# Window attention with GroupNorm on one core: where the last inverses are written, which queue loads what first, and where the moments stand on VectorE

**Profiler page.** How to read it: one execution, slowest core, us unless ns; L and a number is a source line. 1 busy time by engine, 2 the same in 40 slices (tenths; PEclk the granted TensorE clock), 3 DMA queues, 4 the chain that set the end, 5 groups by cost and what they waited for, 6 DMA issues and landing times.

```text
span 1424.1 us, 84387 instructions
## 1 busy us (share of the span) xinstructions
PE 1314.0 (92%) x36486; PEld 1165.8 (82%) x36486; DVE 1069.5 (75%) x2274; ACT 981.9 (69%) x1906; POOL 990.1 (70%) x1777
## 2 busy tenths in 40 slices
PE   0589999999999999999999999999999999999993
PEld 0477888888888888888888888888888888888873
DVE  7777877778777877778777887778777776666664
ACT  1577677777777777776777777767777767777650
...
DMA packets 90863, 113.08 MB, mean 79 GB/s; under 512 B 49581, under 2 KB 82509, under 8 KB 82991
## 3 DMA queue, kind: packets, MB, share of 16 engines
...
...
## 4 chain that ended last, share of the span: by engine, by line
PE 82%; DVE 9%; ACT 3%; issue 3%; DMA 1%; ACTq 0%; POOL 0%; SPq 0%; POOLq 0%; DVEq 0%
PE ps_a L765 13%; PE ps_b L765 13%; PE ps_q L765 13%; PE ps_k L765 12%; PE ps_a L798 10%; PE ps_s L811 9%; PE ps_s L825 5%; PE ps_k L902 3%; PE ps_q L863 3%; DVE neg_max L682 3%; ACT probs L505 2%; DVE stat L542 1%; DMA p<-in_proj_w 1%; DVE q_hi L723 1%; DVE newton L577 1%
## 5 line engine op out<-in xcount | busy, mean ns | idle before, releaser
L682 DVE TENSOR_REDUCE neg_max<-ps_s 77x16 bf16<-77x1232 f32 x256 | 369.7, 1444 | 126.4 <-PE ps_s L825 124.6
L434 POOL TENSOR_TENSOR oT_lo<-o,oT_hi 128x308 f16<-128x308 f32 x253 | 191.1, 755 | 271.3 <-ACT oT_hi L499 270.4
L505 ACT ACTIVATE probs<-ps_s,exp_shift,exp_scale 77x1232 f32<-77x1232 f32 x256 | 349.1, 1364 | 7.3 <-PE ps_s L811 6.1
L358 POOL TENSOR_TENSOR x_split<-x_norm,x_split 112x128 f16<-112x128 f32 (+1 forms) x496 | 205.0, 434 | 69.9 <-ACT x_split L483 69.6
L488 ACT ACTIVATE v_all<-ps_a 77x384 f32<-77x384 f32 x256 | 124.5, 486 | 183.5 <-PE ps_a L765 181.0
L415 POOL TENSOR_TENSOR o<-num,inv_all 128x308 f32<-128x308 f32 x256 | 216.3, 845 | 10.1 <-DMA inv_all<-den_dram 9.3
L765 PE MATMUL ps_a<-wv_hiA,xT 128*128 128x192 f16 x1024 | 210.7, 246 | 6.6 <-ACT num L471 4.2
L798 PE MATMUL ps_a<-probs,v_all 77*32 77x77 f32 x8192 | 194.5, 233 | 1.3 <-issue 1.3
L765 PE MATMUL ps_k<-xT,wqk_hiA 128*128 128x154 f16 x1024 | 189.8, 233 | 0.1
L701 DVE TENSOR_TENSOR k_lo<-ps_k,k_hi 128x308 f16<-128x308 f32 x256 | 123.1, 481 | 87.5 <-ACT k_hi L494 85.9
L765 PE MATMUL ps_b<-wp_hi,oT_hi 128*112 128x192 f16 x684 | 179.5, 262 | 8.1 <-DVE x_ring L688 6.9
...
## 6 DMA issues: line engine op xcount, KB each, us to landing
...
x_ring<-in_x SPq DMA_DIRECT2D x256, 115.5 KB
...
den<-num SPq DMA_DIRECT2D x253, 4.8 KB
den_dram<-inv SPq DMA_DIRECT2D x253, 4.8 KB
...
```

What stands on the lines that cost most here:

```text
L358: return nc.gpsimd.tensor_tensor(out, a, b, ALU.subtract)
L434: nc.gpsimd.tensor_tensor(oT_tokens(oT_lo, o), by_column(o32[o % 2]), oT_tokens(oT_hi, o), ALU.subtract).then_inc(pool_oT, 1)
L505: nc.scalar.activation(probs[i % 2][:, :, :].rearrange("p g (a n) -> p g a n", a=4), scores(), ACT.Exp, bias=exp_shift[0:TOK, :], scale=ex ...
L682: nc.vector.tensor_reduce(neg_max[:, :, :, HD:HD + 1].rearrange("p a g e -> p g (a e)"), scores(), AXIS.X, ALU.max, negate=True).then_inc( ...
```

**Old kernel.**

| what | us |
|---|---|
| median of 3 runs | 1426.45 (1424.04 to 1433.22) |
| the profiled execution: its time | 1425.9 |
| its span | 1424.1 |
| TensorE busy | 1314.0 (92%) |
| VectorE busy | 1069.5 (75%) |
| ScalarE busy | 981.9 (69%) |
| GpSimd busy | 990.1 (70%) |
| chain that ended last: TensorE / VectorE / ScalarE | 82% / 9% / 3% |
| first issue on SyncE's and ScalarE's queues | 0.7 |
| memset of bias_in on GpSimd | 0.58 |
| issue of the two bias transfers | 0.93 |
| issue of the four transfers of proj_w | 1.55 |
| last x_ring update ends | 1416.45 |

**Task.**

```python
x = x + attention(group_norm(x), qkv_w, qkv_b, proj_w, proj_b)
# group_norm: g = v.reshape(B, H, W, 32, 6); (g - mean(g)) / sqrt(var(g) + 1e-5), over H, W and the 6
qkv = xw @ qkv_w + qkv_b                       # xw: 512 windows x 77 x 192
attn = softmax(q @ k.T / sqrt(24))             # for each window and head
out = (attn @ v) @ proj_w + proj_b
```

**Change tried.** Three edits. The inverses of pairs 253 to 255 are written to the raw weights' tiles wA, wB and bias_in, without the wait for GpSimd, and the small reciprocal of the slot comes ahead of them. At the start x for the statistics is issued on SyncE's queue behind the weights, bias and proj_w on ScalarE's queue (and bias_in is cleared first); VectorE takes the magnitudes first and then the two halves' statistics. In the loop the moments' and Newton's operations, but for the two sums read from PSUM, move from behind q_hi to between q_lo and k_lo, in six slots.

```diff
-M1, DEV, SQ, DEV2, M2, SEED, NEWTON, RSTD = 20, 19, 18, 17, 16, 15, 14, 13
+M1, DEV, M2, SEED, NEWTON, RSTD = 20, 19, 18, 17, 16, 14
...
+        def inv_last(b):
+            return (wA, wB, bias_in)[b - (N_PAIRS - LAST)][:, 0:NUM]
...
-            sp.wait_ge(pool_const, 2)
-            b_row = qkv_b.rearrange("(a c) -> a c", a=1)
-            for row in (CB, CB + ROW_G):
-                sp.dma_start(bias_in[row:row + 1, :], b_row).then_inc(dma_w, 16)
-
-            p_rows = proj_w.rearrange("(j g d) c -> g d j c", g=NG, d=HD)
-            for g in range(NG):
-                sp.dma_start(p32[ROW_G * g:ROW_G * g + HD, :, :], p_rows[g, :, :, :]).then_inc(dma_w, 16)
+            for c in range(BLOCKS_IMG):
+                sp.dma_start(x_ring[:, BLOCKS_IMG + c, :, :].rearrange("p c d -> p (c d)"), x_rows[c, :, :])\
+                    .then_inc(dma_stat[c // 2], 16)
...
-            nc.gpsimd.memset(bias_in[:, :], 0.0).then_inc(pool_const, 1)
...
+            nc.gpsimd.memset(bias_in[:, :], 0.0).then_inc(pool_const, 1)
             nc.gpsimd.memset(p32[:, :, :], 0.0).then_inc(pool_const, 1)
...
+                    share = inv_all[o % INV_BUFS][:, :] if o < N_PAIRS - LAST else inv_last(o)
+                    nc.gpsimd.tensor_tensor(o32[o % 2][:, :], num[o % NUM_BUFS][:, :], share, ALU.mult).then_inc(pool_o, 1)
...
-            for c in range(BLOCKS_IMG):
-                nc.scalar.dma_start(x_ring[:, BLOCKS_IMG + c, :, :].rearrange("p c d -> p (c d)"), x_rows[c, :, :])\
-                    .then_inc(dma_stat[c // 2], 16)
+            act.wait_ge(pool_const, 1)
+            b_row = qkv_b.rearrange("(a c) -> a c", a=1)
+            for row in (CB, CB + ROW_G):
+                nc.scalar.dma_start(bias_in[row:row + 1, :], b_row).then_inc(dma_w, 16)
+            act.wait_ge(pool_const, 2)
+            p_rows = proj_w.rearrange("(j g d) c -> g d j c", g=NG, d=HD)
+            for g in range(NG):
+                nc.scalar.dma_start(p32[ROW_G * g:ROW_G * g + HD, :, :], p_rows[g, :, :, :]).then_inc(dma_w, 16)
...
+                if image_at(i, DEV) is not None:
+                    g = image_at(i, DEV)
+                    mean(g)
+                    deviations(g)
+                    square(g)
+                if image_at(i, M2) is not None:
+                    second_moments(image_at(i, M2))
+                if image_at(i, SEED) is not None:
+                    variance(image_at(i, SEED))
+                    seed(image_at(i, SEED))
+                    root_squared()
+                for lead in (NEWTON, NEWTON - 1):
+                    if image_at(i, lead) is not None:
+                        times_variance()
+                        link(next_root(st_root[:, :]))
+                        root_squared()
+                g = image_at(i, RSTD)
+                if g is not None:
+                    times_variance()
+                    next_root(of_image(rstd_all, g)).then_inc(stats_done, 1)
                 k = i + 1
...
-                b = i - NUM_LAG
-                if N_PAIRS - LAST <= b < N_PAIRS:
-                    dve.wait_ge(pe_den, b - (N_PAIRS - LAST) + 1)
-                    dve.wait_ge(pool_o, b - INV_BUFS + 1)
-                    nc.vector.reciprocal(inv_all[b % INV_BUFS][:, :], den_bank(b)).then_inc(dve_last, 1)
                 d = i - INV_LAG
...
+                b = i - NUM_LAG
+                if N_PAIRS - LAST <= b < N_PAIRS:
+                    dve.wait_ge(pe_den, b - (N_PAIRS - LAST) + 1)
+                    nc.vector.reciprocal(inv_last(b), den_bank(b)).then_inc(dve_last, 1)
...
                 if image_at(i, M1) is not None:
-                    mean(image_at(i, M1))
+                    mean_sums(image_at(i, M1))
...
                 if image_at(i, M2) is not None:
-                    variance(image_at(i, M2))
+                    square_sums(image_at(i, M2))
```

53 lines of the change are left out of this document (24 added, 29 removed).

**Estimate beforehand.** TensorE's chain (82%) was taken to bound the middle, other chains the start and end. -9.0 - 2.3 - 6.5 = -17.8 from the 1424.1 span gives 1406.3, plus 2.35 for the median 1408.6 us; range 1401 to 1416.

**Outcome.** Faster: a run takes 1.2% less time than it did.

| | before | after |
|---|---|---|
| median of 4 runs each | 1426.28 (1424.04 to 1433.22) | 1410.74 (1406.82 to 1413.86) |
| ratio, with its 95% interval | 1 | 0.9881 (0.9851 to 0.9910) |
| span of the profiled execution | 1424.1 | 1405.0 |
| first neg_max | 58.19 | 58.32 |
| eight moment slots of an image, seven images in sum | 302.8 | 292.9 |

The table cuts the span at the starts of neg_max, as the prediction did. In this pair of profiles the gain lies in two places, 9.9 us in the seven images' moment slots and 9.1 us at the end, and the start gave nothing. Further down, more profiles of each part give 7.4, 8.0 and 1.4.

A forecast was written before the change was run, and what follows sets the result against it.

The forecast's parts named there:

- The end, -9.0: Last three inverses: without the wait for GpSimd the run ends 9.0 us sooner, bounds -4.6 and -9.9.
- 3.8: End: us from the end of a small reciprocal to the landing of the broadcasts queued behind it on SyncE.
- The clock's price, 0.7: Last projections: TensorE's lowered clock costs 0.7 us of up to 5.1, the stores' queue hiding most.
- rival D: Last projections: all 66 matmuls run at half clock, 4.6 us over the forecast, 1413.2; chance 0.08.
- other chain at the end, such as the stores: Sign of being wrong: at the end a chain that does not move with GpSimd sets the time.
- The start, -2.3: New queues and order of statistics: moments 1.5 us earlier, normalising gains 1.9, moments lose 1.2; bounds -6.0 and +1.0.
- can move ... at 4.0, beside x again: 12.7: Start: proj_w on ScalarE's queue moves from 4.0, takes 8.7 us beside x as before, lands at 12.7.
- Rival B: Start: proj_w lands at 15 or later, its queue alternating with x's packet by packet; gain 0, 1410.9; chance 0.12.
- The middle, -6.5: Moments between q_lo and k_lo: cost per image falls from 2.3 to 1.3 us, seven images; bounds -11.9 and +7.
- Rival A: Middle: the stall only moves, delaying k_lo costs as much as delaying neg_max did; gain 0, 1415.1; chance 0.15.
- Rival C: Middle: operations between q_lo and k_lo each wait for a whole GpSimd operation; slower than before, up to 1473; chance 0.03.
- The signs: What would show it right: reciprocals without idle time, pair 253 earlier, magnitudes and moments on time, short small operations.

The follow-up runs named there:

- c_stores: Kernel after with bias and proj_w on SyncE's queue ahead of x, additions of projections 246 and 247 earlier, 56 unused TensorE multiplications; 0.9884 of the kernel before.
- a_no_start: Kernel after with the start's edit (queues, memsets, order of statistics) undone; 0.9892 of the kernel before.
- e_warm2: Kernel after with unused TensorE multiplications, 16 ahead of the last neg_max and 56 ahead of the last projections; 1414.7 us against 1426.9 before, one run each.
- p_start: Kernel before with the start's edit alone (two queues, memsets, order of VectorE's statistics); 0.9983 of the kernel before.
- p_mid: Kernel before with the middle's edit alone (moments and Newton's steps between q_lo and k_lo); 0.9922 of the kernel before.
- m_double: Kernel after with each image's deviations and square done twice in their slot, same values; 1428.1 us against 1434.7 before, one run each.

**Why the prediction was right, point by point.**

**The end, -9.0: measured -9.1 in this pair and -8.0 over the profiles, in part by errors that cancel.** The mechanism is right: no wait for GpSimd ahead of the big reciprocals; either half of the edit alone gives 5.7 us at oT_lo, both 7.4. The term's working had two steps that failed. Pair 253 was put 14.7 us after the last neg_max and came at 16.7. "Big reciprocal of 253 from 1384.9" and "an x_ring update 0.5" put the small reciprocal of 252 at 6.4; it ended at 7.7, since with the clock down TensorE's matmul of the sums and a projection were late (in c_stores and a_no_start, clock up, it ended at 6.2, as predicted). And "3.8" for the round trip was 4.5, with the broadcasts of 252 landing behind those of 251 in the same queue, 6.9 us after the inverse. Against these 2 us stand 1.7 from the first of the last projections to the end (14.4 to 12.7), where the prediction had put a loss of 0.7.

**The clock's price, 0.7, and rival D, 4.6.** D's fact came true, its price didn't: the clock was at 0.50 for the first 17 of the last matmuls, and with it held at 1.00 (e_warm2) the end was no shorter. "The stores behind fill their queue and hide most of it" was the right sentence; they hid all. The price of about 1 us that the clock does have lies 3 to 6 us behind the last neg_max, where the prediction had none. The "other chain at the end, such as the stores", named among what would prove it wrong, is what ends the run.

**The start, -2.3: measured +0.1 in this pair, -1.4 between the six profiles of either start.** The failed step is the landing of proj_w: "can move ... at 4.0, beside x again: 12.7". It kept the rate of the earlier trace rows, packet for packet, 0.51 us a pair. Now nearly two packets of x went for each small one, and 192 pieces at some 50 in 3 us are 11.5 us; it took 12.2, from 3.57 to 15.8. Over the six profiles VectorE's first magnitude, which waits for that landing, begins at 14.4 to 15.8. Rival B's landing "at 15 or later" came true in four of them, but not its gain of nothing: with a landing at 15.0 (p_start) the two other terms (moments beside the splits, predicted +1.2, measured +1.5; normalising without them, predicted -1.9, measured -2.8 from the second sum to the first transposes, 8.45 to 5.69) still made a small gain, 0.65 us against before's own profile. The rest of the 1.4 is that the old start is mostly slower than in that profile: its magnitudes began at 20.74, those of the other five at 20.95 to 22.32. The estimate by the Trainium skill, "DMA: Bandwidth & Descriptors", section "Why a DMA increments its semaphore by 16 and not by 1", came to 12.2 with the same rate and missed for the same reason; no run here tells 12 engines from 16.

**The middle, -6.5: measured -9.9 in this pair, -9.2 alone, -7.4 over the profiles.** Of this term the size was right and the first two figures have chance in them. The cost that stays was predicted as 1.3 us an image, made of 0.37, 0.19, twice 0.08 and 0.6 for TensorE's own sums; measured 0.31 (DEV), 0.15 (SEED), 0.13 and 0.01, and 0.28 and 0.33 (M1, M2), 1.2 in sum. What moments cost before was predicted as 2.3, and the medians of the table give 42.64 - 40.39 = 2.25 against undisturbed slots; after, 41.61 - 40.39 = 1.2. So a median image gained 1.03 us where 1.0 was predicted. The sums of the images give more (before 43.26 an image, after 41.84) through single slots that ran long, more of them in before's profile. Rival A is refuted by p_mid's stage and interval. Rival C's mechanism exists (m_double), just behind where the kernel's three operations end, and hardly came into play in the loop: the mean, at 0.17 to 0.32 us over the seven images, never waited for a whole operation of GpSimd.

**The sum.** -9.1 + 0.1 - 9.9 - 0.2 (rest) = -19.1 between the two profiles, -17.8 predicted. The medians differ by 15.5: the profiled execution of the kernel after was its fastest run. By the medians of the stages, -8.0 - 1.4 - 7.4 = -16.8. The gains of end and start were put 1.0 and 0.9 us too high and the middle's 0.9 too low. So part of how near the total is was luck.

**The signs.** Of what was named as showing it right, the small operations (0.29 to 0.33 us in the slot shown) and the slot after the first (0.33 longer than undisturbed) came true. The magnitudes at 12.7 (15.8), the moments near 30 (33.1) and pair 253 nearly 9 us earlier (7.1) did not; the idle time ahead of the big reciprocals fell to 1.07, and what is left of it is TensorE's.
